# Two rounds of gather and scatter on a graph: visits wait by a count of landed tiles, constants are added ahead of the sums, and the second table is scaled by one product

**Trace summary.** One profiled execution on the slowest core, in us unless ns is written; L12 is line 12 of the kernel. 1 busy time (PEld: TensorE's weight loads), 2 busy tenths in 40 slices (PEclk: granted clock), 3 DMA queues, 4 the chain that ended last, 5 costly groups with the idle time before them and its releaser, 6 DMA issues.

```text
span 7051.3 us, 202882 instructions
## 1 busy us (share of the span) xinstructions
PE 4032.9 (57%) x60793; PEld 3060.8 (43%) x60794; DVE 4449.7 (63%) x12754; ACT 2004.7 (28%) x5160; POOL 4661.7 (66%) x4819
## 2 busy tenths in 40 slices
PE   7977787888888888745245655654645645000000
PEld 5643355555555555645245544644644645000000
DVE  8988898999999999744755655655655655200000
ACT  0036677677777777422300000000000000000000
POOL 0012477777777777777377777777777775677777
PEclk9988999999999999866666766766766767555555
DMA  0001111111111111111111111111111111111111
GB/s 16 0 20 47 38 38 39 40 38 38 40 38 38 40 38 38 40 39 38 65 39 39 39 39 39 40 39 39 39 39 39 39 39 31 70 52 56 53 52 51
DMA packets 167940, 282.13 MB, mean 40 GB/s; under 512 B 79516, under 2 KB 79526, under 8 KB 167264
## 3 DMA queue, kind: packets, MB, share of 16 engines
q0 software_dynamic: 151040, 219.19, 14.6%
q1 hardware_dynamic: 12976, 54.75, 2.0%
q10 hardware_dynamic: 3760, 6.16, 0.3%
HBM read 227.84 MB, written 51.96 MB: 40 GB/s over the span
## 4 chain that ended last, share of the span: by engine, by line
POOL 41%; issue 23%; PE 16%; DVE 10%; DMA 7%; DVEq 2%; ACT 0%; POOLq 0%; SPq 0%; ACTq 0%
POOL scratch L399 30%; POOL acc L434 11%; PE ps L567 9%; DMA scratch<-table,source 6%; PE ps L639 6%; DVE acc L1006 3%; DVE late L985 2%; DVE late L996 2%; DVE place_i L963 1%; PE ps L692 1%; DVEq L1004 1%; DVE picked L957 0%; DVEq L996 0%; DMA scratch<-edge_index 0%; DVE acc L282 0%
## 5 line engine op out<-in xcount | busy, mean ns | idle before, releaser
L399 POOL DMA_INDIRECT scratch<-table,source x3920 | 3753.7, 958 | 1275.0 <-issue 1163.1
L639 PE MATMUL ps<-scratch,late 128*128 x52800 | 2753.5, 214 | 1496.6 <-DMA scratch<-table,source 1366.8
L639 PEld LDWEIGHTS ps<-scratch,late 128*128 128x128 f16 x52800 | 2495.0, 112 | 2012.4 <-issue 1771.1
L1006 DVE TENSOR_TENSOR acc<-acc,ps 128x256 f32 x4400 | 1816.1, 413 | 1273.2 <-PE ps L639 1239.7
L996 DVE TENSOR_SCALAR late<-ramp,target 128x512 f16<-128x512 f16 x3850 | 1382.0, 359 | 111.7 <-PE ps L639 87.2
L491 ACT ACTIVATE late<-prt_onehot,scratch 125x128 f16<-125x128 f16 x4000 | 1216.7, 387 | 465.9 <-DVE prt_onehot L814 360.3
L567 PE MATMUL ps<-late 125*128 125x440 f16 x4000 | 1072.9, 359 | 234.3 <-DVE late L985 220.8
L434 POOL DMA_INDIRECT acc<-lookup,ask_i x800 | 754.9, 944 | 268.0 <-issue 243.5
L985 DVE TENSOR_SCALAR late<-ramp,tcol 125x440 f16<-125x440 f16 x2000 | 714.7, 364 | 0.1
L502 ACT ACTIVATE late<-distance,one_col 128x512 f16<-128x512 f16 x550 | 396.9, 722 | 523.3 <-PE ps L639 487.7
L368 POOL CAST scratch<-acc 128x896 bf16 (+1 forms) x14 | 15.2, 1087 | 686.2 <-DVE acc L1085 686.2
(11 more groups left out here) (131 smaller groups left out, 1035.0 us busy)
## 6 DMA issues: line engine op xcount, KB each, us to landing
scratch<-table,source POOLq DMA_INDIRECT x3920
out<-acc SPq DMA_DIRECT2D x40, 640.0 KB, 3.0
table<-scratch SPq DMA_DIRECT2D x28, 672.0 KB, 3.4
acc<-lookup,ask_i POOLq DMA_INDIRECT x800, 2.4
lookup<-acc SPq DMA_DIRECT2D x4, 1568.0 KB, 5.1
late<-embT ACTq DMA_DIRECT2D x47, 128.0 KB, 2.6
scratch<-edge_index SPq DMA_DIRECT2D x2, 976.6 KB
ask_i<-r_input SPq DMA_DIRECT2D x1, 400.0 KB, 17.2
```

The lines of the kernel that those rows point to most:

```text
L399: pool.indirect_dma_start(out=place, out_offset=None, in_=table[r], in_offset=bass.IndirectOffsetOnAxis(ap=source[:, t:t + 1], axis=0)).th ...
L639: last = pe.matmul(visit_ps[k][:, n * FEAT:(n + 1) * FEAT], target_onehot[:, k, n * P:(n + 1) * P], row[:, part * FEAT:(part + 1) * FEAT], ...
L1006: dve.tensor_tensor(dst, dst, visit_ps[k].rearrange("p (n f) -> p n f", f=FEAT), ALU.add).then_inc(visits_added, 1)
```

**Old kernel.**

| what | value |
|---|---|
| time, median of 3 runs | 7057.31 us (7053.2 to 7062.15) |
| profiled execution, and its span | 7053.06 us, span 7051.3 us |
| busy: PE, DVE, ACT, POOL | 4032.9, 4449.7, 2004.7, 4661.7 us |
| tile fetches, POOL L399, 3920 | busy 3753.7 us, 958 ns each; idle before them 1275.0 us |
| lookup fetches, POOL L434, 800 | busy 754.9 us, 944 ns each; idle before them 268.0 us |
| adds of visits, DVE L1006, 4400 | 413 ns each |
| one-hots of targets, DVE L996, 3850 | 359 ns each |
| scaled copies of 125x128, ACT L491, 4000 | 387 ns each |
| last write of `lookup` issued | at 6034.40 us |

**Task.**

```python
def gcn_conv(x, W, b, row, col, num_nodes):
    h = x @ W
    loop = jnp.arange(num_nodes, dtype=row.dtype)
    row_sl = jnp.concatenate([row, loop])
    col_sl = jnp.concatenate([col, loop])
    deg = jax.ops.segment_sum(jnp.ones_like(col_sl, dtype=h.dtype), col_sl, num_segments=num_nodes)
    dinv = jax.lax.rsqrt(jnp.maximum(deg, 1.0))
    norm = dinv[row_sl] * dinv[col_sl]
    msg = h[row_sl] * norm[:, None]
    out = jax.ops.segment_sum(msg, col_sl, num_segments=num_nodes)
    return out + b
h1 = gcn_conv(emb, W1, b1, row, col, NTOKEN)      # 64 -> 128
lookup = gcn_conv(h1, W2, b2, row, col, NTOKEN)   # 128 -> 64
return lookup[input]                              # 512 x 200 indices
```

**Change tried.**

- **Waits of visits.** The constant row of places (`visits`, row 1) carries, in the eighth word of each visit batch, how many tile batches of the whole round must have landed (times 128). SyncE waits for each tile batch in turn and adds 128 to `landed_of[r]`. TensorE takes the number out of the word and waits for it, in all 55 visit batches of a chunk. When tiles may be written over is not changed.
- **Constants.** With deg the degree and sqrt(deg) = deg*dinv, c*sqrt(deg) is added to `acc` before the last chunk of round one, and b2*sqrt(deg) before round two, in 196 VectorE instructions of 64 elements each time. The additions of the constants behind the rounds go.
- **Second table.** One product by dinv*dinv per piece in place of product, addition and product; four buffers in place of two; the low part is written by the subtraction itself, in both tables. ScalarE makes two copies per piece in place of three.
- **End scaling.** One product per quarter: two quarters on VectorE, one on GpSimd, and one on ScalarE in 49 activations.
- A few more short VectorE instructions before the sort.

```diff
-            if isinstance(b, int) and b == GB - 1:
+            if b == GB - 1:
                 return gathered[2], TILE_BATCH * (r * CHUNKS + c + 1)
-            return (lambda i, x: (gathered[x], i * TILE_BATCH + TILE_BATCH * ((r * CHUNKS + c) * PER_CHUNK + 1)))(*b)
+            return gathered[b % 2], TILE_BATCH * ((r * CHUNKS + c) * PER_CHUNK + b // 2 + 1)
...
             eng.tensor_tensor(part, part, dinv[:, q * QT:(q + 1) * QT].unsqueeze(2).broadcast_to([P, QT, FEAT]),
                               ALU.mult).then_inc(step, 1)
-            eng.wait_ge(step, done + 1)
-            eng.tensor_tensor(part, part, b2_rep[:, :].unsqueeze(1).broadcast_to([P, QT, FEAT]),
-                              ALU.add).then_inc(step, 1)
...
+            def count_landings(r):
+
+                for c in range(CHUNKS):
+                    for b in range(GB):
+                        sp.wait_ge(*landed(r, c, b))
+                        sp.sem_inc(landed_of[r], P)
...
-                pool.tensor_tensor(rest[:, b, :, :], rest[:, b, :, :], split[:, b, :, 1, :], ALU.subtract).then_inc(part_step, 1)
-                pool.wait_ge(part_step, done + 4)
-                pool.sem_inc(waits_passed, 1)
-                pool.tensor_copy(split[:, b, :, 2, :], rest[:, b, :, :]).then_inc(part_lo, 1)
+                pool.tensor_tensor(split[:, b, :, 2, :], rest[:, b, :, :], split[:, b, :, 1, :], ALU.subtract).then_inc(part_lo, 1)
...
+                for p in range(PIECES + 2):
+                    if p < PIECES:
+                        act.wait_ge(scaled, p + 1)
+                        if p >= SPLITS:
+
+                            act.wait_ge(second_written[p % SPLITS], 16 * (p // SPLITS))
+                        act.copy(split[:, p % SPLITS, :, 0, :], tiles_of(p)).then_inc(part_hi, 1)
+                    if p >= 2:
+                        act.wait_ge(rest_hi, p - 1)
+                        act.copy(split[:, (p - 2) % SPLITS, :, 1, :], rest[:, (p - 2) % SPLITS, :, :]).then_inc(part_mid, 1)
...
+            act.wait_ge(visits_added, 2 * BATCHES * W8 + CREDIT)
+            for t in range(2 * QT, 3 * QT):
+                act.activation(acc[:, t, :], acc[:, t, :], ACT.Copy, scale=dinv[:, t:t + 1]).then_inc(act_scaled, 1)
...
-            def open_visits(r, c, b, g):
+            needed = pe.alloc_register("needed")
+
+            def load_places(r, g):
 
                 pe.load(place_of, visits[1:2, bass.ds((g - r * BATCHES) * W8, W8)])
-                if b is not None:
-                    pe.wait_ge(*landed(r, c, b))
+                pe.reg_alu(needed, place_of[W8 - 1], (1 << 15) - P, ALU.bitwise_and)
+                pe.reg_alu(place_of[W8 - 1], place_of[W8 - 1], P - 1, ALU.bitwise_and)
+
+            def wait_landed(r):
+                pe.wait_ge(landed_of[r], needed)
...
+            step(dve.tensor_tensor(dtmp[:, :], dinv[:, :], dinv[:, :], ALU.mult))
+            step(dve.tensor_tensor(deg[:, :], deg[:, :], dinv[:, :], ALU.mult))
+
+            def add_constant(r, row, added):
+
+                dve.wait_ge(visits_added, added + CREDIT)
+                with dve.Fori(0, NB) as n:
+                    for k in range(BT):
+                        tile = acc[:, bass.ds(n * BT + k, 1), :].rearrange("p a f -> p (a f)")
+                        dve.scalar_tensor_tensor(tile, row[:, :], deg[:, bass.ds(n * BT + k, 1)], tile, ALU.mult,
+                                                 ALU.add).then_inc(constant_added, 1)
+                dve.wait_ge(constant_added, (r + 1) * NT)
 
             def make_table():
...
+                for p in range(PIECES + 3):
+                    if p < PIECES:
+                        dve.tensor_tensor(tiles_of(p), tiles_of(p), dtmp[:, p * PT:(p + 1) * PT].unsqueeze(2).broadcast_to([P, PT, FEAT]),
+                                          ALU.mult).then_inc(scaled, 1)
+                    if p >= 3:
+                        b = (p - 3) % SPLITS
+                        dve.wait_ge(part_mid, p - 2)
+                        dve.tensor_tensor(split[:, b, :, 2, :], rest[:, b, :, :], split[:, b, :, 1, :],
+                                          ALU.subtract).then_inc(part_lo, 1)
...
             dve.wait_ge(decode_step, CHUNKS * DEC)
+            add_constant(0, c_rep, (CHUNKS - 1) * VB * W8 - len(LATE_ADDS))
...
             find_asked()
+            add_constant(1, b2_rep, BATCHES * W8)
...
-            for q in range(3):
+            for q in range(2):
                 scale_lookup(dve, q, lookup_scaled)
```

More of the change, by code:

```diff
@@ L34 @@
 RINGT = RINGB * W8
-RECIPROCAL = (1 << 16) // RINGT + 1
+RECIPROCAL = (1 << 18) // RINGT + 1
 SLOTS = NB * W8
@@ L39 @@
 PIECES, PT = 14, NT // 14
+SPLITS = 4
 OUT_TILES = LOOKUPS // P
@@ L58 @@
 assert P * NT * BN < CODE * CODE and GB % RINGB == RINGB // 2 and VB == GB + LAG and GB == CB - 1 and LAG * W8 == NB - 1 and LAG == AHEAD
-assert all(t * RECIPROCAL >> 16 == t // RINGT for t in range(GT + RINGT // 2))
+assert all(t * RECIPROCAL >> 18 == t // RINGT for t in range(CHUNKS * GT)) and CHUNKS * GT * RECIPROCAL < 1 << 23
+assert W8 % BT == 0 and RINGT <= P and CHUNKS * GB * P < 1 << 15
 assert CB % 2 == 0 and GROUPS == CB - 1 and PT * 2 == 7 * BT
@@ L97, in build @@
         SPN = PT * FEAT
[L98 to L101, removed]
+        split = scratch[:, 0:SPLITS * 3 * SPN // 2].bitcast(BF16).rearrange(
+            "p (b t c f) -> p b t c f", b=SPLITS, t=PT, c=3)
+        rest = scratch[:, SPLITS * 3 * SPN // 2:SPLITS * 5 * SPN // 2].bitcast(F32).rearrange(
+            "p (b t f) -> p b t f", b=SPLITS, t=PT)
         ramp8 = sb("ramp8", [P, NB, W8], F16)
@@ L132, in build @@
         visit_no = sb("visit_no", [P, BT], F32)
-        ended = scratch[:, 5 * SPN:5 * SPN + CHUNKS * BT * NB].bitcast(F32).rearrange(
+        ended = scratch[:, 0:CHUNKS * BT * NB].bitcast(F32).rearrange(
             "p (c k n) -> p c k n", c=CHUNKS, k=BT)
@@ L139, in build @@
         visit_at = sb("visit_at", [P, 2, CHUNKS * BT], I32)
+        ends_batch = sb("ends_batch", [P, 1], F32)
         visits = sb("visits", [2, CHUNKS * CV], I32)
@@ L213, in build @@
         deg_step = sem("deg_step")
+        constant_added = sem("constant_added")
         root_taken = sem("root_taken")
@@ L239, in build @@
         gathered = [sem(f"gathered_{which}") for which in ("even", "odd", "last")]
+        landed_of = [sem(f"landed_of_{r}") for r in range(2)]
         waits_passed = sem("waits_passed")
@@ L243, in build @@
         visits_added = sem("visits_added")
-        scale_step = sem("scale_step")
         scaled = sem("scaled")
@@ L248, in build @@
         part_mid = sem("part_mid")
-        rest_mid = sem("rest_mid")
         part_lo = sem("part_lo")
         table_written = [sem(f"table_written{b}") for b in range(2)]
+        second_written = [sem(f"second_written{b}") for b in range(SPLITS)]
         ask_step = sem("ask_step")
         lookup_scaled = sem("lookup_scaled")
+        act_scaled = sem("act_scaled")
         pool_scaled = sem("pool_scaled")
@@ L262, in build @@
         DEC = 9
-        PARTS = 4
+        PARTS = 3
         PAIRS = PIECES // 2
@@ L272, in landed, with tiles_of @@
         def landed(r, c, b):
-            if isinstance(b, int) and b == GB - 1:
+            if b == GB - 1:
                 return gathered[2], TILE_BATCH * (r * CHUNKS + c + 1)
-            return (lambda i, x: (gathered[x], i * TILE_BATCH + TILE_BATCH * ((r * CHUNKS + c) * PER_CHUNK + 1)))(*b)
+            return gathered[b % 2], TILE_BATCH * ((r * CHUNKS + c) * PER_CHUNK + b // 2 + 1)
         def scale_lookup(eng, q, step):
             part = acc[:, q * QT:(q + 1) * QT, :]
-            done = 2 * q if step is lookup_scaled else 0
             eng.tensor_tensor(part, part, dinv[:, q * QT:(q + 1) * QT].unsqueeze(2).broadcast_to([P, QT, FEAT]),
                               ALU.mult).then_inc(step, 1)
-            eng.wait_ge(step, done + 1)
-            eng.tensor_tensor(part, part, b2_rep[:, :].unsqueeze(1).broadcast_to([P, QT, FEAT]),
-                              ALU.add).then_inc(step, 1)
+        def tiles_of(p):
+            return acc[:, p * PT:(p + 1) * PT, :]
         def piece_of(i, b):
@@ L305, in _, with write_first @@
             sp.dma_start(ask_i[:, :], r_input.rearrange("(p t) -> p t", p=P)).then_inc(ask_loaded, 16)
-            def write_table(r):
+            def write_first():
                 with sp.Fori(0, PAIRS) as i:
                     for b in range(2):
-                        sp.wait_ge(part_lo, i * 2 + (r * PIECES + b + 1))
-                        sp.dma_start(table_v[r][:, bass.ds((i * 2 + b) * PT, PT), :],
+                        sp.wait_ge(part_lo, i * 2 + (b + 1))
+                        sp.dma_start(table_v[0][:, bass.ds((i * 2 + b) * PT, PT), :],
                                      split[:, b, :, :, :].rearrange("p t c f -> p t (c f)")).then_inc(table_written[b], 16)
@@ L320, in _ @@
```

(72 more changed lines are left out.)

**After the run.** Run time went down by 1.6%.

The changed kernel takes 6950.85 us (median of 4 runs, 6929.37 to 6952.33) against 7059.11 us (4 runs, 7053.2 to 7062.15) of the kernel before beside it: 108 us less, ratio 0.9841, 95% interval 0.982 to 0.9861. The profiled execution took 6929.37 us, with a span of 6927.6 us. The other three took 6950 to 6952, some 20 us more; where two profiled executions of this kernel differ is shown further down.

What follows compares the result with a forecast made beforehand. GpSimd's tile fetches were taken to set the pace within rounds, so only the stretches outside them shorten. Round ends 60, second table 37 and end scaling 15, less 2, save 110 us: 6947 us, range 6915 to 6980.

Steps and rivals of the forecast that it cites:

- the change leaves the fetches alone: Inside the rounds: GpSimd's tile fetches set the pace unchanged, so only what follows each round's last fetch can shorten.
- The count saves about 30 us at the end of each round: End of both rounds: one or two visit batches remain after the last landing, 9 to 15 us; saves 60 in all.
- The second table falls from 93 to 56 us: Between the rounds: 14 pieces at most 3.3 us each, 47 us, plus about 9 to fill, drain and write; saves 37.
- The end scaling saves 15 us: Last add to first lookup fetch: 43.6 us becomes 29, 49 ScalarE activations in 19 us, then 10 us to the fetch.
- The extra short instructions cost about 2 us: Before the sort: the added short instructions cost about 2 us.
- The constants' additions, 40 to 80 us twice, are hidden behind the fetches: Both rounds: 196 instructions at 0.2 to 0.4 us each time, hidden since visits may fall some seven batches behind.
- The feared way to 7109 us: Both rounds: additions at 0.41 us stop the fetches in full, 2 x 81 us comes back; slower was given 0.03.

**Why the prediction was right: four local gaps, and the fetches nearly untouched.**

The forecast was 6947 us, in a range of 6915 to 6980. Measured were 6950.85 us. The fetches of GpSimd set the pace inside each round, so the main cause of the 108 us is that less work stands where no fetch runs: behind the last fetch of each round, between the rounds, and ahead of the lookup fetches. In the two traces these four stretches shrink by 29.6, 35.7, 29.6 and 16.5 us, 111 together, while the fetching of the two rounds took 2522 and 2477 us before and 2518 and 2476 after. That the change leaves the fetches alone, on which the forecast rests, was right but for a few us: with the old waits alone put back, round one's fetching took 2528 us against 2518, some 6 us of it because a fetch took about 7 ns longer; why is open.

- **"The count saves about 30 us at the end of each round."** Right in mechanism and size, and the largest part. Before, seven visit batches of 5.9 us ran behind the last landing though six had their tiles already; after, two run. The stretch from the last fetch to the last add fell from 45.6 to 15.9 us in round two, and from the last fetch to the first product from 45.8 to 16.2 in round one. With the old waits alone put back the kernel took 7015.6 us against 6953.2, and both stretches were 45 us again: 57.6 of these 62.4 us.
- **"The second table falls from 93 to 56 us, paced by VectorE's two remaining instructions, at most 3.3 us per piece."** It fell to 57.5. That the two instructions taken away matter most was right in this sense: with three VectorE instructions per piece in place of one product, and the new pipeline kept, the stretch was 87.0 us and the kernel took 32 us more. The pace was named wrongly for the steady part, where a piece takes 3.7 us and ScalarE waits for a write to land; up to 3362.9 us, the first third of the stretch, VectorE is never idle. The timeline of the changed kernel there:

```profile
3373.39 2.32 POOL L410 TENSOR_TENSOR scratch<-acc,scratch 128x896 f32<-128x896 f32 x1 [1.37 <-ACT scratch L495]
3374.19 2.47 DVE L880 TENSOR_TENSOR scratch<-scratch 128x896 bf16<-128x896 f32 x1 [0.21 <-ACT scratch L498]
3376.07 0.94 ACT L495 CAST scratch<-acc 128x896 bf16<-128x896 f32 x1 [1.91 <-DMA table<-scratch]
3376.58 1.08 DVE L875 TENSOR_TENSOR acc<-acc,dtmp 128x896 f32<-128x896 f32 x1
3376.91 0.93 ACT L498 CAST scratch<-scratch 128x896 bf16<-128x896 f32 x1
3377.08 2.31 POOL L410 TENSOR_TENSOR scratch<-acc,scratch 128x896 f32<-128x896 f32 x1 [1.37 <-ACT scratch L495]
3377.88 2.47 DVE L880 TENSOR_TENSOR scratch<-scratch 128x896 bf16<-128x896 f32 x1 [0.21 <-ACT scratch L498]
```

  The copy of the high part (L495) waits until the piece four before is written; the copy of the middle part (L498) stands behind it on ScalarE, the subtraction (L880) waits for that, and the write for the subtraction. Two copies of 0.94, a subtraction of 2.47 and a write of 3.0 us, 7.35, carry two pieces: 3.7 each. VectorE's 1.08 + 2.47 = 3.55 per piece is just below it, so the error was small, which is luck: four buffers happen to bring the ring down to VectorE's pace. With three buffers in place of four the ring turns once per piece, 6.9 us, the stretch was 92.0 us with no instruction added, and the kernel took 36 us more.
- **"The end scaling saves 15 us, with ScalarE last at 19 us, and then 10 us to the first lookup fetch."** It saved 16.5, by two errors that cancel in part. ScalarE's 49 activations took 11.8 us, since 64 elements cost less (332 ns issued every 241) than the 128-element copies that the bound was taken from (387 ns); it and VectorE's two quarters (12.0 us) ended together, and the last write was issued 14.3 us behind the last add. From that issue to the fetch it was 12.8 us; the four large writes of `lookup` took 6.9 us each from issue to landing (median), against 5.1 before. With the old scaling put back the stretch was 43.5 us and the kernel 16.7 us slower.
- **"The extra short instructions cost about 2 us."** VectorE's first product of ranks in the first sort started at 443.99 us before and at 445.94 after: 1.95.
- **"The constants' additions, 40 to 80 us twice, are hidden behind the fetches."** They took 48.5 us in round one and 59.6 in round two (0.28 us each, and some register work between them), and no visit was added for that long. The ring of 14 tile batches took it up: without any of them the kernel took 6949.2 us against 6953.2, and the rounds' fetching took as long. The feared way to 7109 us, in which the additions stop the fetches in full, did not happen: an addition cost 0.28 us and not the 0.41 of a visit's add, and a pause of 49 to 60 us is shorter than the seven batches, some 70 us, by which visits may fall behind by the ring's count; where that limit lies no run tested.

The spread between executions is no gain of the change: the profiled one is some 20 us faster than its siblings. They were not profiled; the same kernel profiled again was 17.2 us longer, 16.8 of it ahead of the first fetch.

**What to carry to other kernels.**

Find the engine that sets the pace, and list the stretches in which it does not run; work that moves from such a stretch to anywhere beside the pacing engine is a gain in full (here 111 us in four stretches), even if it costs more in total, as 392 small additions in place of a few large ones did. Let a consumer wait for what it reads and not for its own number: a fixed lag of six batches was paid at the end of each round. When buffers are reused through a DMA, add up the whole ring of copy, compute and write over the pieces that it holds, and not only the busiest engine.

**What the runs showed of the hardware.**

- VectorE and GpSimd took turns at instructions with two inputs in SBUF: the one that began second ended only when the other had been done for a fixed time. In the timeline of seven lines above, GpSimd's subtraction ends at 3373.39 + 2.32 = 3375.71 us, and VectorE's, begun beside it, at 3376.66, 0.95 later; VectorE's product then ends at 3377.66, and GpSimd's subtraction, begun at 3377.08, at 3379.39, 1.73 later. In all eight traces the lags at the second table are the same, 0.95 and 1.74, to 0.01 us. So a VectorE instruction of 128x896 took 1.08 us where it began first and up to 2.8 where it began second, and GpSimd's 1.88 and up to 2.8. At the end scaling VectorE's first quarter of 128x3136, begun 0.05 us ahead of GpSimd's, took 3.42 us, and GpSimd's quarter and VectorE's second took 8.7 each. The Trainium skill, "GPSIMD Engine Reference", section Specifications, says that GpSimd's SBUF interfaces are shared with VectorE, with contention for VectorE instructions that have two SBUF inputs; the trace agrees. The mean of the low part's subtraction (2.17 us) was higher than the 1.47 before (there written as f32), since 11 of the 14 took over 2 us, against 3 before.
- The time to the first fetch went with TensorE's granted clock in the first sort. The busy time by windows (window: length, busy us of PE, PEld, DVE, ACT, POOL, granted clock, DMA share, GB/s) of the changed kernel:

```profile
550.00:650.00 100.00, 77.20 (x386) 36.93 (x387) 86.08 (x239) 69.93 (x231) 24.24 (x17) 0.95 0.15 54
650.00:750.00 100.00, 78.32 (x386) 36.93 (x384) 85.36 (x237) 71.87 (x237) 24.01 (x16) 0.93 0.13 46
```

  and of the same kernel profiled again:

```profile
550.00:650.00 100.00, 78.31 (x371) 36.19 (x370) 84.36 (x229) 68.05 (x225) 25.77 (x17) 0.91 0.13 46
650.00:750.00 100.00, 81.11 (x363) 37.74 (x362) 81.05 (x223) 67.92 (x224) 23.73 (x16) 0.86 0.13 46
```

  At 0.93 and 0.95 of full speed TensorE got 386 matmuls done in 100 us, at 0.91 it got 371 and at 0.86 363. The levels are 1.2 GHz (0.5) and 2.4 GHz (1.0), and these windows mix them. Over 450 to 800 us the granted clock, averaged by length, was 0.92 (first fetch at 809.9 us), 0.90 (817.2, the kernel before), 0.87 (826.6) and 0.85 (831.4, three instructions per piece). TensorE's share of busy time was alike, 77 to 81%, and what makes the granted clock differ no run here shows. That the clock sets the time is read from these pairs; no run changed the clock alone.
- Adding 128 to a semaphore per landed tile batch on SyncE, and a wait of TensorE on a number from memory, cost some 0.3 us at the end of a round: from the last fetch's issue to the first matmul it is 5881.76 - 5877.80 = 4.0 us, against 5959.01 - 5955.35 = 3.7 before.
